# Extra tie replacements in one chain of blocks, and another order of the last slots' norm work

### Which function is being tuned?

```python
def _adj_from_feats(Xa, W1, W2, W3):          # nucleus (top-p 0.9) attention
    logits = (Xa @ W1) @ W2 @ (Xa @ W3).T
    idx = jnp.argsort(-logits, axis=1)
    vals = jnp.take_along_axis(logits, idx, axis=1)
    csum = jnp.cumsum(softmax(vals), axis=1)
    k_i = jnp.sum(csum < 0.9, axis=1) + 1     # how many entries a row keeps
    keep = ranks < k_i, taken back to the old order
    return softmax(jnp.where(keep, logits, -inf))
h = relu(layernorm(x))                        # x: 2048 x 256
S = adj + eye                                 # 2048 x 2048
Rf = S / S.sum(axis=1)[:, None];  Rb = S / S.sum(axis=0)[:, None]
Xf, Xb, Xa, Z = h, h, h, 0
for s in range(2):
    A = _adj_from_feats(Xa, W1, W2, W3)
    Xf, Xb, Xa = Rf @ Xf, Rb @ Xb, A @ Xa
    Z += Xf @ U1[s] + Xb @ U2[s] + Xa @ U3[s]
out = x + layernorm(h + Z) * gamma + beta
```

### Which lines change?

The block `mend` no longer loads the flag again: it compares the register that `mask` had loaded for its own branch. The chain of `If` blocks, each with a compare of its own, becomes a chain of plain blocks in which each one ends with one compare that goes on to the next block or back to the main program. ACT sums, squares and normalizes the last tiles ahead of the copies of tile 14 and tile 15, where it did so behind them. DVE finishes the groups 1, 2 and 3 ahead of the last tile's adds, and for the last tile it adds the adjacency product first (`read_acc`) and the attention product second (`add_z`); ACT's row sum of that tile waits for `add_z`.

```diff
             def sum_rows(a):
-                act.wait_ge(acc_read, NT + a + 1)
+                if a < NT - 1:
+                    act.wait_ge(acc_read, NT + a + 1)
+                else:
+                    act.wait_ge(z_read, NT)
...
-            for n in range(5, NT + 8):
+            for n in range(5, NT + 4):
                 a = n - 4
+                if n == NT + 2:
+                    last_norm(n)
+                if n == NT + 3:
+                    last_norm(n)
+                    last_norm(n + 1)
+                    sum_squares(NT - 2)
+                    normalize(3)
...
-                last_norm(n)
+                if n < NT + 2:
+                    last_norm(n)
+            sum_rows(NT - 1)
+            sum_squares(NT - 1)
+            normalize(4)
...
-            before_mend = {}
+            before_mend, flag_of = {}, {}
...
-                before_mend[s, a] = nc.cur_bb
+                before_mend[s, a], flag_of[s, a] = nc.cur_bb, flagged
...
-                mended = nc.cur_bb
-                flagged = V.value_load(worst[0:1, k:k + 1], min_val=0, max_val=2 * BAD)
-                dve.br_cmp(flagged, IS_BAD, on_true=f"retry_{s}_{a}", on_false=f"cut_{s}_{a}", comp_op="IS_GE")
-                nc.switch_bb(f"cut_{s}_{a}")
+                mended, flagged = nc.cur_bb, flag_of[s, a]
+                dve.br_cmp(flagged, IS_BAD, on_true=f"retry_{s}_{a}", on_false=f"cut_{s}_{a}_{always}", comp_op="IS_GE")
                 for i in range(always, max(ROUNDS)):
-                    with ExitStack() as more:
-                        if i > always:
-                            more.enter_context(dve.If(flagged >= 8 * i + 1))
-                        for ins in cut_ties(s, k, i, i + 1):
-                            drained(ins)
-                dve.br(f"keep_{s}_{a}")
+                    nc.switch_bb(f"cut_{s}_{a}_{i}")
+                    for ins in cut_ties(s, k, i, i + 1):
+                        drained(ins)
+                    if i + 1 < max(ROUNDS):
+                        dve.br_cmp(flagged, 8 * i + 9, on_true=f"cut_{s}_{a}_{i + 1}", on_false=f"keep_{s}_{a}", comp_op="IS_GE")
+                    else:
+                        dve.br(f"keep_{s}_{a}")
...
-                    dve.wait_ge(z_read, u + 1)
+                    dve.wait_ge(z_read, min(u + 1, NT - 1))
...
             def add_z(a):
                 dve.wait_ge(ax_done, 4 * (NT + a) + 4)
-                dve.wait_ge(z_added, NT)
+                if a < NT - 1:
+                    dve.wait_ge(z_added, NT)
+                else:
+                    dve.wait_ge(acc_read, 2 * NT)
...
-            for n in range(5, NT + 5):
+            for n in range(5, NT + 4):
...
-                if n == NT + 3:
-                    finish(1)
-                    finish(2)
-            finish(3)
+            for n in (1, 2, 3):
+                finish(n)
+            read_acc(1, NT - 1)
+            add_z(NT - 1)
             finish(4)
```

### What does the profiler show before the change?

How to read it: one execution, slowest core, us unless ns; L and a number is a source line. 1 busy time by engine, 2 the same in 40 slices (tenths; PEclk the granted TensorE clock), 3 DMA queues, 4 the chain that set the end, 5 groups by cost and what they waited for, 6 DMA issues and landing times. The chain is left out here.

```text
span 969.0 us, 14152 instructions
## 1 busy us (share of the span) xinstructions
PE 823.4 (85%) x4326; PEld 690.6 (71%) x4326; DVE 753.5 (78%) x1966; ACT 551.7 (57%) x745; POOL 537.6 (55%) x1391
## 2 busy tenths in 40 slices
PE   0896999999998989989968498979969897959993
PEld 0775888778887778779867476858758775748773
DVE  6668899989998898424556779989798998879753
ACT  2365567666676664337765476757747774843104
POOL 3015554556545652135887658885858886755101
PEclk9987999999999999979989799998979998979997
DMA  5039667776676744000000242120222220722301
GB/s 182 1 127 284 197 185 219 206 227 208 196 218 195 242 149 109 1 1 1 1 1 1 94 168 88 61 114 1 88 88 88 87 87 5 269 88 84 113 22 44
DMA packets 25299, 109.98 MB, mean 113 GB/s; under 512 B 2944, under 2 KB 10880, under 8 KB 19072
## 3 DMA queue, kind: packets, MB, share of 16 engines
q1 hardware_dynamic: 22912, 92.23, 26.3%
q0 software_dynamic: 2304, 16.78, 8.9%
HBM read 73.35 MB, written 35.65 MB: 112 GB/s over the span
## 5 line engine op out<-in xcount | busy, mean ns | idle before, releaser
L1003 ACT COPY pt<-trp 128x512 f32<-128x512 f32 x128 | 72.3, 588 | 238.9 <-PE trp L774 178.4
L983 ACT ACTIVATE junk<-e,tr 128x2048 fp8e4<-128x2048 f32 x64 | 128.1, 2001 | 30.1 <-POOL tr L309 27.6
L788 PE MATMUL ms<-xa,pt 128*128 128x256 f32 x512 | 126.1, 397 | 5.4 <-ACT pt L1003 5.4
L991 ACT ACTIVATE junk<-e,tr 128x2048 fp8e4<-128x2048 f32 x64 | 128.3, 2005 | 3.5
L788 PE MATMUL ms<-hy,pt 128*128 128x256 f32 x512 | 115.9, 379 | 0.8 <-ACT pt L1003 0.8
L788 PEld LDWEIGHTS ms<-xa,pt 128*128 128x128 f32 x512 | 98.1, 199 | 21.6 <-issue 9.2
L774 PE MATMUL trp<-ident,e 128*128 128x128 f32 x512 | 73.5, 284 | 43.7 <-DVE p_inv L1393 42.3
L1265 DVE MAX8 cand<-win 128x8 f32<-128x128 f32 x512 | 105.3, 279 | 2.2
L788 PEld LDWEIGHTS ms<-hy,pt 128*128 128x128 f32 x512 | 94.8, 190 | 13.4 <-issue 1.2
L774 PEld LDWEIGHTS trp<-ident,e 128*128 128x128 f32 x512 | 63.0, 146 | 56.6 <-DVE p_inv L1393 47.2
L1254 DVE SCALAR_TENSOR_TENSOR win<-e,tr 128x1024 f32<-128x1024 f32 x64 | 82.8, 1294 | 18.1 <-POOL tr L309 16.3
(11 more groups left out here) (228 smaller groups left out, 2093.1 us busy)
## 6 DMA issues: line engine op xcount, KB each, us to landing
s_rows<-in_adj_dram SPq DMA_DIRECT2D x16, 1024.0 KB, 8.6
st_store<-st_hi SPq DMA_DIRECT2D x32, 512.0 KB, 3.2
st_store<-st_lo SPq DMA_DIRECT2D x32, 512.0 KB, 4.1
colacc<-in_adj_dram POOLq DMA_DIRECT2D x16, 1024.0 KB, 11.1
st_even<-st_store SPq DMA_DIRECT2D x8, 2048.0 KB, 7.7
st_odd<-st_store SPq DMA_DIRECT2D x8, 2048.0 KB, 7.9
x_in<-in_x_dram SPq DMA_DIRECT2D x2, 1024.0 KB, 7.1
x_again<-in_x_dram SPq DMA_DIRECT2D x1, 2048.0 KB, 11.2
```

Of the source, the lines that this page charges most:

```text
L788: last = nc.tensor.matmul(ms[:, 0:D], pt[:, j % 2, b, :], rhs[:, i, :], start=(i == 0), stop=(i == NT - 1))
L983: nc.scalar.activation(junk[:, :], e[:, k, :], ACT.Relu, bias=tr[:, k, 0:1], scale=-1.0, accum_out=gs[:, k, 0:1], saturate=False).then_inc ...
L991: nc.scalar.activation(junk[:, :], e[:, k, :], ACT.Sign, bias=tr[:, k, 0:1], scale=-1.0, accum_out=gs[:, k, 1:2], saturate=False).then_inc ...
L1003: nc.scalar.copy(pt[:, j % 2, :, :], trp[j % 2][:, :]).then_inc(pt_copied, 1)
```

### How fast was the old version?

| | |
|---|---|
| median of 3 runs | 970.31 us |
| profiled execution, its own time | 972.43 us |
| its span | 969.0 us |
| mean granted TensorE clock | 0.944 |
| PE / DVE / ACT / POOL busy | 85% / 78% / 57% / 55% |
| chain that ended last, by engine | DVE 15%, PE 10%, POOL 7%, issue 6%, ACT 3% |
| L1370 MATCH_REPLACE8, 128x2048 | 36 times, 2276 ns each |
| L1391 mask with sum, 128x2048 | 32 times, 2354 ns each |

### Did it help?

Run time stayed within half a per cent, down by 0.47%.

The changed kernel takes 966.51 us (median of 12 runs, 963.84 to 972.00) and the kernel before 971.73 us (12 runs, 967.66 to 973.92): a ratio of 0.9953, 95% interval 0.9934 to 0.9972, so faster by about half a per cent (the two medians alone would give 0.9946, a difference of 5.2 us). The forecast was 962.0 us, with a range up to 965.8 us.

The account below looks back on a forecast made before the run. The prediction took DVE to bound the middle, and a line of small steps between engines the end. Mends 3.2 us plus tail 5.4 us gave 8.6 us off 970.3, so 961.7, stated as 962.0 us, range 959.0 to 965.8 us.

Parts of the forecast that it names:

- What bounds the middle: Middle of the kernel: DVE bounds it, and the chain of waits runs through the mend block in all four tiles needing it.
- the second load and the far compare: Way into a mend, 2.01 us idle: these two cost some 1.2 us; dropping the load was to save 0.5 us.
- four mends give 4 x 0.8 us: Middle: each mend saves 0.5 us going in and 0.3 us coming back, 3.2 us in all, all on the path.
- way to no gain: Mends: new blocks lie elsewhere, some 2 us more fetching each, 8 us back, about 970 us; within 0.5% given 0.10.
- Tail: End of the kernel, after PE's last product: three steps on DVE and ACT together save 5.4 us.
- starting as soon as PE ends: Last tile: with groups 1 to 3 finished during the adjacency product, DVE's `add_z` need not wait, 2.9 us less.
- the adjacency add ahead of it: Last tile: `read_acc` goes ahead of `add_z`, hidden behind PE; its two passes save 1.0 us.
- no normalization between row sum and squares: Tile 15 on ACT: group 3's normalization of 1.57 us no longer lies between these two steps, 1.5 us less.
- What follows is unchanged: End of the kernel: squares, scales on POOL, one normalization, three short passes and the store stay as before, with no gain.

### Why was the prediction wrong?

**What bounds the middle: right.** All four mends (the out-of-line blocks that remove surplus ties in four tiles) lay on the chain that ended last, and each was forecast to give 0.8 us without its second load and its extra compares. In tiles 6, 10 and 12 they gave 1.1, 0.8 and 1.2 us (less idle time on the way in, and a shorter step from the start of the mend's work to the first work back in the main program). Tile 4 gave 0.8 us once its code was moved (with 8 unexecuted instructions ahead of it: way in 1.58 us for 2.01, step 3.14 us for 3.54). So the code itself is worth 3.9 us, a little more than the 3.2 us of the forecast. The reading behind it, that the second load and the far compare cost some 1.2 us of the 2.01 us on the way in, was off: they took 0.7 us, and the rest was the end of a wait of 2.8 us behind the branch, which the change could not shorten.

**The step that failed: "four mends give 4 x 0.8 us".** It took one mend as a sample of all. The main cause of the shortfall is that the new, shorter code put tile 4's mend across a border between two blocks in which DVE's code is fetched. DVE then stood idle for 1.94 us inside the mend, between two instructions that follow each other, and for 5.87 us on the way back, where it had been 0.81 us. That is 6.6 us lost in one tile: the step through the mend took 10.46 us instead of 3.54 us, and the way in 0.32 us less. With 8 instructions that never run added ahead of it, and nothing else changed, the kernel took 961.45 us beside 972.08 us for the kernel before (ratio 0.9883 against 0.9953), and the gaps were gone; with 16 they stood at tile 6 instead (1.94 and 5.79 us) and the kernel took 968.06 us. That the waits are for code is an inference from these shifts and from the packets of instructions: every kernel with such a gap has 51 in its span and every one without has 48. The forecast's way to no gain named fetching, but as 2 us more in each mend; it was 6.6 us in one and none in three.

**Tail: right in kind, too small.** It was forecast as 5.4 us from three steps: `add_z`, DVE's add of tile 15's attention product, starting as soon as PE ends (2.9 us; measured 2.9), the adjacency add ahead of it (1.0; measured 1.1), no normalization between row sum and squares (1.5; measured 1.35). "What follows is unchanged" missed 1.4 us: POOL's three operations on one column took 2.38 us while DVE was busy with the group before and 0.93 us while DVE stood idle. With the new order of the last slots alone the kernel took 966.67 us beside 972.08 us, and the stretch from tile 15's mask to the end fell from 38.6 to 31.9 us.

**Not forecast at all: the end of the program.** 1.6 us lay outside the profiled span. The last two instructions of DVE's program lay right ahead of a border of code (at places 61 and 62 of 128, with the border at 63 or 64), and the shorter program moved them away from it. With the old code shifted by 16 unexecuted places the time outside the span fell from 3.4 to 1.8 us; all five other kernels with the last block elsewhere had 1.8 us as well, and the two with it at 61 and 62 had 3.4 us and one more packet of instructions, 2.7 us behind the end of the span.

**The sum.** Tail -6.9, the three mends off the border -3.1, outside the span -1.6, tile 4 +6.6: -5.0 us, and the medians differ by 5.2 us. (In the profiled pair the changed kernel is also some 2 us ahead at the first mend, where no instruction in the profile changed; twelve executions of the kernel before spread over 6 us. Behind that it lost another 1.2 us in waits outside the mends, not traced further: -2.0 + 6.6 - 3.1 + 1.2 is the 2.8 us by which it is later at tile 15's mask.) The forecast was -8.6 us. The mends came out 6.7 us worse than forecast, and two gains that the forecast did not have, 1.5 us in the tail and 1.6 us behind the span, hid nearly half of that by luck. The forecast also started from 970.3 us, the median of three runs, and twelve gave 971.7 us, which makes 1.4 us of the miss of 4.5 us; from its own start the measured ratio would give 965.7 us, just inside the range.

The Trainium skill, "SBUF — State Buffer", section "SBUF: two separate sides", says that VectorE with two SBUF inputs and GpSimd exclude each other on a shared pair of ports. The passes of DVE in question read two tensors in SBUF, and with them in parallel POOL's 0.19 us operation took 0.56 us and ended 0.05 us behind the end of a pass, as that rule would have it. In the same trace POOL's 0.19 us operation on three columns, at 958.51 us, kept its 0.19 us beside a pass of DVE at 958.46 us that reads one of its tensors from PSUM. No run here held everything else still, so which resource they shared stays open.

### What carries over to other kernels?

A branch out of line is priced by where its code lies as well as by what it does. Before a control-flow edit is judged, look at each visit to the far block by itself: a gap of some microseconds put down to issue, between two neighbouring instructions or on the way back, with more packets in the instruction queue, may be a border of code, and a few unexecuted instructions of padding test it and mend it (6.6 us here: 968.06 against 961.45 us in two kernels that differ only in 8 such instructions). Such padding fits one program; the next edit of the code can undo it. At the end of this kernel 6.9 us came from finishing DVE's and ACT's waiting work while PE still computed, and 1.4 us of that because POOL's small operations then ran undisturbed.

### What did the runs show of the hardware?

- DVE's code behaves as if it arrived in blocks of 128 instructions (packets of 8192 bytes), with a border fixed in the program: shifts of 0, 8, 16 and 50 places put the gap where the count by 128 says, or removed it. The four kernels with a gap have 51 packets of instructions in the span, the four without have 48.
- A branch to a mend is followed by a wait of 2.7 to 3.1 us until the mend's first instruction, at all four tiles in all eight profiled kernels. A DVE pass that started ahead of the branch goes on meanwhile, so 1.4 to 2.2 us are idle where one runs and 3.6 to 4.4 us where none does (both with the mend's load or compare).
- A jump out and back costs little on the way back (0.4 to 0.6 us in the changed kernel) as long as the far code stays within one block: about two packets per visit. When it crosses into the next, the way back takes 4.3 to 6.2 us, with packets ahead of its end that a visit without a crossing does not have. That the block to return to has been pushed out and is fetched again is an inference from the packets and not shown by itself.
- The profiled span leaves out 1.8 or 3.4 us of the measured time, 3.4 us where the last two instructions of DVE's program lie right ahead of a border; there one more packet of instructions follows 2.7 us behind the span.
